# Zeroing the sums, degrees and lists of a graph network by DMA from ScalarE's queue instead of by GpSimd's memsets

**Trace summary.** How to read it: one execution, slowest core, us unless ns; L and a number is a source line. 1 busy time by engine, 2 the same in 40 slices (tenths; PEclk the granted TensorE clock), 3 DMA queues, 4 the chain that set the end, 5 groups by cost and what they waited for, 6 DMA issues and landing times. The chain is left out here.

```text
span 2130.9 us, 50766 instructions
## 1 busy us (share of the span) xinstructions
PE 1718.8 (81%) x12607; PEld 1445.3 (68%) x12607; DVE 1507.7 (71%) x4261; ACT 1131.7 (53%) x2510; POOL 1447.4 (68%) x1474
## 2 busy tenths in 40 slices
PE   2868888887888888788888767728998888888887
PEld 1437766666666667666676645518888888888886
DVE  8537777777777777777777746617777777777775
ACT  0324434434444344344344303319889988888886
POOL 3437777777777777777777714546777777777774
PEclk9999889999989999999889966759999999999998
DMA  1334444544444444444444404755555555555553
GB/s 42 118 113 141 131 130 131 143 131 132 131 130 136 136 136 132 129 133 140 124 142 130 115 25 64 80 87 153 157 148 152 152 155 156 154 150 156 152 153 88
DMA packets 218941, 272.10 MB, mean 128 GB/s; under 512 B 73478, under 2 KB 170060, under 8 KB 218900
## 3 DMA queue, kind: packets, MB, share of 16 engines
q1 hardware_dynamic: 161557, 171.66, 30.1%
q0 software_dynamic: 44224, 91.79, 15.7%
q10 hardware_dynamic: 13120, 8.19, 1.2%
HBM read 253.19 MB, written 18.31 MB: 127 GB/s over the span
## 5 line engine op out<-in xcount | busy, mean ns | idle before, releaser
L596 POOL DMA_INDIRECT e_gathered<-p_table,e_idx x832 | 802.7, 965 | 287.7 <-issue 265.8
L1367 POOL DMA_INDIRECT all_hT<-w_table,e_idx x550 | 523.3, 951 | 187.0 <-issue 168.0
L1403 PE MATMUL ps<-all_hT,all_h 128*125 128x129 f32 x3300 | 422.4, 284 | 84.9 <-DVE all_h L1489 83.7
L1403 PEld LDWEIGHTS ps<-all_hT,all_h 128*125 128x125 f32 x3300 | 398.7, 196 | 106.1 <-DVE all_h L1489 103.8
L1489 DVE SCALAR_TENSOR_TENSOR all_h<-all_iota,late_at_node,ps 128x250 f32<-128x250 f32 x800 | 325.0, 469 | 174.5 <-ACT ps L1445 173.3
L697 ACT ACTIVATE e_silu<-e_z 128x512 f32<-128x512 f32 x208 | 130.9, 629 | 513.7 <-DVE e_z L723 513.6
L608 PE MATMUL ps<-e_one,e_silu 128*128 128x42 f32 x1664 | 230.4, 291 | 172.2 <-ACT e_silu L697 129.9
L1436 ACT ACTIVATE all_aggT<-e_s_src,all_hT 128x250 f32<-128x250 f32 x825 | 335.1, 490 | 59.3 <-DMA all_hT<-w_table,e_idx 52.2
L654 PEld LDWEIGHTS ps<-all_w,e_attr 128*128 128x128 f32 x1664 | 312.3, 221 | 64.0 <-DMA e_attr<-in_attrT 15.4
L654 PE MATMUL ps<-all_w,e_attr 128*128 128x128 f32 x1664 | 335.9, 327 | 15.3 <-DMA e_window<-q_split 15.3
L608 PEld LDWEIGHTS ps<-e_one,e_silu 128*128 128x128 f32 x1664 | 207.5, 196 | 207.2 <-ACT e_silu L697 155.2
(11 more groups left out here) (247 smaller groups left out, 2220.2 us busy)
## 6 DMA issues: line engine op xcount, KB each, us to landing
e_attr<-in_attrT SPq DMA_DIRECT2D x104, 512.0 KB
all_h<-w_table SPq DMA_DIRECT2D x150, 198.0 KB
e_rel<-edge_rows SPq DMA_DIRECT2D x104, 252.0 KB
e_window<-w_table SPq DMA_DIRECT2D x125, 198.0 KB
e_gathered<-p_table,e_idx POOLq DMA_INDIRECT x832
all_hT<-w_table,e_idx POOLq DMA_INDIRECT x550
e_window<-q_split SPq DMA_DIRECT2D x208, 31.5 KB
n_x<-in_x SPq DMA_DIRECT2D x20, 320.0 KB
```

Source lines behind the costliest of these rows:

```text
L596: pool.indirect_dma_start(b.gathered[u][:, j * H:(j + 1) * H], None, d.p_table[:, :], bass.IndirectOffsetOnAxis(ap=b.idx[u][:, j:j + 1], a ...
L1367: pool.indirect_dma_start(b.rows[a][:, t * WT:(t + 1) * WT], None, d.w_table[:, :], bass.IndirectOffsetOnAxis(ap=b.idx[a][:, t:t + 1], axi ...
L1403: ins = pe.matmul(sums_ps[u][:, h, :], b.hot[a % 2][:, t * BN + h * BH:t * BN + (h + 1) * BH], b.rows[a][:, t * WT:t * WT + AW], start=(a ...
```

**Old kernel.**

| | before |
|---|---|
| time, median of 3 runs | 2128.55 us (2126.83 to 2129.1) |
| time of the profiled execution | 2132.82 us |
| its span in the trace | 2130.9 us |
| busy: TensorE matmul, VectorE, ScalarE, GpSimd | 81%, 71%, 53%, 68% |
| end of the preparation (first work of the next stage) | 46.23 us |
| VectorE and GpSimd busy from 1.5 to 17.0 us | 15.28 us, 15.43 us |

**Computes.**

```python
h = relu(layernorm(x))
# layer 0: message network over the edges, summed at dst, update network
m = silu(concat(h[src], h[dst], edge_attr) @ msg_W1 + msg_b1) @ msg_W2 + msg_b2
agg = segment_sum(m, dst, 6250)
h_new = silu(concat(h, agg) @ upd_W1 + upd_b1) @ upd_W2 + upd_b2
x = x + layernorm(h + h_new) * gamma + beta
# layer 1: attention over the same edges, summed at row = src
h = relu(layernorm(x)); Wh = h @ W
e = exp(-leaky_relu(Wh[src] @ a[:128] + Wh[dst] @ a[128:], 0.2))
x = x + elu(segment_sum(e[:, None] * Wh[dst], src) / segment_sum(e, src)[:, None])
```

**Modification.** GpSimd keeps its iotas and the memset of `zeros`. The three large memsets leave it. ScalarE waits for `zeros` and issues three DMAs that copy a 512-byte row of `zeros` over and over into `aggT`, `degree` and `lists`, and it waits for all three at the end of the preparation. `tiles` splits the free dimension into pieces of 128 elements, and `over_tiles` repeats the source for each of them.

```diff
@@ prepare, @block.gpsimd
             pool.memset(m.zeros[:, :], 0.0).then_inc(s.zeros_ready, 1)
-            pool.memset(m.aggT[:, :], 0.0).then_inc(s.sums_zeroed, 1)
-            pool.memset(m.degree[:, :], 0.0).then_inc(s.sums_zeroed, 1)
-            pool.memset(m.lists[:, :], 0.0).then_inc(s.sums_zeroed, 1)
-            pool.wait_ge(s.sums_zeroed, 3)
+            pool.wait_ge(s.zeros_ready, 1)
+
+        @block.scalar
+        def _(act):
+            act.wait_ge(s.zeros_ready, 1)
+            act.dma_start(tiles(m.aggT[:, :]), over_tiles(m.zeros[:, 0:H], [P, NT, H])).then_inc(s.sums_zeroed, 16)
+            act.dma_start(tiles(m.degree[:, :]), over_tiles(m.zeros[0:2, 0:H], [2, NT, H])).then_inc(s.sums_zeroed, 16)
+            act.dma_start(tiles(m.lists[:, :]), over_tiles(m.zeros[0:3 * NB, 0:H], [3 * NB, LC // H, H])).then_inc(s.sums_zeroed, 16)
+            act.wait_ge(s.sums_zeroed, 48)
```

**After the run.** Change in run time: -0.31%.

| | before | after |
|---|---|---|
| median of 20 runs each | 2128.78 us (2120.92 to 2133.81) | 2121.12 us (2112.03 to 2128.66) |
| span of the profiled execution | 2130.9 us | 2123.3 us |
| first work of the stage behind the preparation | 46.23 us | 37.44 us |
| DMA packets of ScalarE's queue | 13120, 8.19 MB | 22353, 12.90 MB |

The ratio is 0.9969, with a 95% interval of 0.9954 to 0.9984: faster by 0.31%, or 7.7 us by the medians.

A forecast was written before the change was run, and what follows sets the result against it. The prediction took VectorE, in step with GpSimd's memsets, to set the preparation's pace up to 21 us, then the ids' load. Casts ending near 9.5 instead of 17.5 us gain 8 us, giving 2120.6 us, range 2117 to 2127.

The forecast's parts named there:

- The casts are held by the memsets and take about 0.7 us without them: Preparation, VectorE: casts of dst (5.65 us) and src (4.50 us) wait for GpSimd's memsets; about 0.7 us each without them.
- The ids have moved by 5.5 us: Preparation, load of the ids: in the kernel before, their 832 KB have moved by about 5.5 us, from the slices' sum.
- the zeroing beside them delays them to about 8 us: Preparation: 4.7 MB of zeroing on the same 16 DMA engines puts the ids at about 8 us (6 to 9.5).
- The zeroing is hidden: Preparation, ScalarE's DMAs: 4.7 MB at 200 to 320 GB/s take 15 to 24 us, ending at 22 to 32 us.
- The way to a slower kernel: Preparation: SBUF copies in 512 B pieces at 100 GB/s take 47 us; barrier 4 us later, 2133 us; slower: chance 0.07.
- The gain stays to the end: Stages behind the preparation: same data at the same distances, so the 8 us, 0.38%, stay.
- the sum: Preparation: casts end near 9.5 instead of 17.5 us, 8 us gained; VectorE and TensorE end near 37 instead of 45.3.

**Why the prediction was right, and where its terms were off.**

The forecast was 2120.6 us, in a range of 2117 to 2127, which is 8 us less than before. The median is 2121.12 us. That the two lie within 1 us is partly luck: the median of the kernel before moved by 3.1 us from one set of runs to the next.

The main cause: while one of GpSimd's large memsets ran, VectorE's casts and scalar operations from one SBUF tile to another, over 75x50 elements and more, did not finish until it ended. With the memsets gone VectorE runs the same operations in their own time (the identity 0.29 us instead of 5.39, the cast of src 0.69 instead of 4.50), and the preparation, whose pace VectorE set, is over at 37.44 us instead of 46.23. These 8.79 us agree with the gain of 7.7 us by the medians (2128.78 to 2121.12; ratio 0.9969, 0.9954 to 0.9984). The proof is the run that kept ScalarE's DMAs of the sums and degrees and gave GpSimd three memsets of the old sizes again, two of them into tiles that are not in use: its preparation ended at 46.26 us and its ratio to the kernel before was 1.0001.

The Trainium skill (SBUF — State Buffer, Who interferes with whom) says that VectorE's second pair of ports is GpSimd's pair, and that it is an exclusive lock, held for a whole instruction. The traces agree: the held operations end about 0.1 us behind the memsets' ends (7.08 after 6.99, 12.53 after 12.44), whatever their own time is.

Not every operation was held. With the memsets moved behind the reduction of the ids, three scalar operations over 128x1, started 0.1 to 0.3 us behind the start of a memset of 5.57 us (5.50 in the kernel before), took their usual 0.13 to 0.14 us. A cast over 128x1 that was recorded with 3.96 us stood in order behind a held one. No copy out of PSUM, no reduction and no operation on two tiles came first in line beside a large memset, so whether those are held is open.

- **The casts are held by the memsets and take about 0.7 us without them: right.** They take 0.69 us each. But in the kernel before the cast of dst, recorded with 5.65 us, was not the one that the memset of the degrees held. The scalar operation ahead of it, which makes the identity matrix, was held until 12.53, and the cast ended 0.53 us later. Its time in the row was mostly waiting in VectorE's own order. The memset of the lists even had to wait for this cast: recorded with 4.54 us, it took 3.97 us in the run where no such cast stood in its way.
- **The ids have moved by 5.5 us, and the zeroing beside them delays them to about 8 us: both terms mis-sized.** With no zeroing by DMA at all, in the run that moved the memsets behind the reduction, VectorE's cast of the ids started at 7.17 us; with the zeroing issued only behind the ids, 7.28; with the change, 7.37. So the ids are ready at about 7.2 us, and the zeroing costs them 0.1 to 0.2 us. The 5.5 us took all bytes moved up to then for the ids, though the weights' loads were issued from 1.6 us on, and left out the time from the last byte to the engine that waits. How the missing 1.7 us divide between the two no run shows. The two errors, ids too early and a delay too long, nearly cancelled, which is luck: 8 us of gain were forecast, 8.8 us came.
- **The zeroing is hidden: right.** It ended before 30 us, inside the forecast 22 to 32 us, and the work of VectorE ends at 36.5 us.
- **The way to a slower kernel, copies from SBUF to SBUF at 100 GB/s, which would end the zeroing near 50 us: it did not happen.** The 100 GB/s came from no row. The DMA engines moved 289 to 359 GB/s from 7 to 18 us, while the sums were being zeroed, and 90 to 214 GB/s from 19 to 29 us.
- **The gain stays to the end: right, within what the runs allow.** The stage behind the preparation, a pass over the nodes, takes 106.47 us after and 106.46 before. The profiled spans differ by 7.6 us, and the interval of the ratio, 3.4 to 9.8 us, holds the 8.8 us.
- **What the sum did not ask: which memset costs.** The forecast moved all three as one. With the memset of the sums alone back on GpSimd the preparation ended at 37.39 us (ratio 0.9959, 0.9942 to 0.9977): it runs from 1.56 to 6.99 us, in which VectorE waits for the ids anyway. The 8.8 us are those of the other two. The memset of the degrees kept VectorE off the ids until 12.53 us, 5.2 us past the 7.37 us at which their cast starts after the change. The memset of the lists held it from 13.06 to 16.93 us, another 3.9 us. The two casts themselves took 0.2 us less than after the change.

**What to carry to other kernels.**

Where a cast or scalar operation of VectorE is recorded with several us and ends a tenth of a us behind a memset of GpSimd's, suspect that it was held, and look for its own time in a stretch where GpSimd is idle. VectorE's 15.28 busy us of the 15.5 from 1.5 to 17.0 us were mostly waiting here. A hold cost only what went beyond the engine's next wait for something else, so set each of GpSimd's instructions against that wait (here the landing of the ids at 7.2 us) before moving it: one of three cost nothing, and all three moved later cost 4.65 us more. Zeroing by DMA from a queue with nothing else to do was nearly free beside loads here (0.1 to 0.2 us), as its bytes landed 7 us before VectorE's last step of the stage.

**What the runs showed of the hardware.**

- The hold works both ways. In the run with the memsets behind the reduction, the first memset was recorded with 6.53 us instead of 5.43 while VectorE went through four short operations (11.93 to 13.2 us), and only then were VectorE's held. The Trainium skill (SBUF — State Buffer, SBUF: two separate sides) has it that whichever starts first gets the ports for the whole instruction. The first of the four, started at 11.93 us, agrees. The other three started behind the memset's recorded start of 12.07 us and still went first; why is open.
- TensorE was not held: eight transposes took 1.59 us beside that memset (from 14.96 us), and 1.59 us after the change with no memset running.
- The time of a memset goes by the elements of a partition, not by partitions: 128x6400 took 5.43 us, 2x6400 5.50 us, and 75x4608, where nothing stood in its way, 3.97 us.
- VectorE's own memset of 128x1664 took 1.45 us with a memset of GpSimd beside it (before) and 1.45 us without (after): it was not held. It reads nothing from SBUF; whether that is the reason was not tried.
- An issue can take far longer than 0.4 us. Behind the copy of the sums (6400 pieces of 512 B) ScalarE's queue spent 14.62 us on the issue of the degrees, 100 pieces. SyncE's two loads of `all_u` took 2.32 us to issue instead of 0.91. Both waits fell where nobody needed the engine. The Trainium skill (DMA: Bandwidth & Descriptors, Queues, rings and completion order) has the queues of SyncE and ScalarE feed the same 16 DMA engines. The slower issues of SyncE are in line with it, and what held them was not tried.
- The lists (75 partitions) were zeroed at 141 to 214 GB/s for most of their time, the sums (128 partitions) at about 290 GB/s, each by the rate of all DMAs together in its stretch. Why was not tried.
- The pass over the nodes behind the preparation, the same code in all kernels, took 106.46 us before and 106.47 after. In the experiments it took 96.38 us (three memsets beside the DMAs), 101.46 (the memset of the sums alone), 101.91 (the zeroing behind the ids) and 106.28 (the memsets behind the reduction). Such a difference is more than the whole effect of the change in some pairs, so one pair of spans would not have shown it; the end of the preparation, 46.23 against 46.26 us and 37.44 against 37.39 and 37.35, does. The rows of that pass show a mean granted clock of 1.00 (2.4 GHz) in the three slow ones and 0.61, between that and the 0.50 of 1.2 GHz, in the fastest. Yet the same 128x256 matmul took 613 ns on average in the fastest and 707 in the kernel before. The record of the clock and the matmul's time do not go together there, and the cause stays open.
